# Six-block perceiver kernel: where the layer-norm factors are made, which engine squares the queries, and extra products on TensorE between stages

### What does this kernel compute?

```python
def _layernorm(x, axis=-1, eps=1e-05):
    m = jnp.mean(x, axis=axis, keepdims=True)
    v = jnp.var(x, axis=axis, keepdims=True)
    return (x - m) / jnp.sqrt(v + eps)
...
    x = x + _L0_xattn_ref(_layernorm(x, axis=-1), ctx_512, L0_xattn_Wq, L0_xattn_Wkv_expand, L0_xattn_Wout)
    x = x + _L0_attn_ref(_layernorm(x, axis=-1), L0_attn_g_norm, L0_attn_Wq, L0_attn_Wkv, L0_attn_Wout, L0_attn_g_out)
    x = x + _L0_ffn_ref(_layernorm(x, axis=-1), L0_ffn_Wr, L0_ffn_br, L0_ffn_W1, L0_ffn_W2)
    x = x + _L1_xattn_ref(_layernorm(x, axis=-1), ctx_512, L1_xattn_Wq, L1_xattn_w_kc_q, L1_xattn_w_kc_kv, L1_xattn_W_qr, L1_xattn_W_kr, L1_xattn_Wo)
    x = x + _L1_attn_ref(_layernorm(x, axis=-1), L1_attn_Wq, L1_attn_bq, L1_attn_Wk, L1_attn_bk, L1_attn_Wv, L1_attn_bv)
    x = x + _L1_ffn_ref(_layernorm(x, axis=-1), L1_ffn_router_w, L1_ffn_gate_w, L1_ffn_up_w, L1_ffn_down_w)
```

```python
        xn = _layernorm(x, g_norm)
        q = xn @ Wq
        kv = xn @ Wkv
        ...
        q = _l2norm(q * SCALE) * s
        k = _l2norm(k) * s
        sim = jnp.einsum('bhid,bjd->bhij', q, k)
        attn = softmax(sim)
        out = einsum(attn, v) @ Wout
        return _layernorm(out, g_out)
```

### Which lines change?

It has these parts:

- `roots` can work on a part of the tiles. The factors of tiles 0 to 14 are made in the preceding stage's last step, before the residual of tile 15 (for the shared-key, feed-forward, causal and routing stages). The factor of tile 15 is made in the stage itself: statistics, then the chain for one tile, after tile 1 is normalised (in routing: after tile 3). The first stage and the folding stage still make all 16 at once.
- In the shared-key attention ScalarE squares the query products from PSUM itself, straight after its copy, and GpSimd's block is gone; a product buffer is free again when the squares are made. VectorE normalises the key ahead of scaling the scores, and TensorE turns the key after `weigh` and not before it.
- TensorE makes extra products of the identity and 512 columns, whose results nobody reads, at starts and ends of stages: 1 at the starts of the shared-key, feed-forward and causal stages, 1 or 3 at ends, 4 at the start of routing and 32 after its counts.
- In the folding stage the wide products (`out_weights`) come ahead of the narrow ones.

The diff, cut (left out: new semaphore names, the remaining copies of the edits of `take`, and one spare PSUM buffer for routing):

```diff
@@ -98,7 +99,7 @@
         self.moments = sb("moments", [P, TILES, 2])
         self.work = sb("moments_work", [P, 8 * TILES])
-        self.root = Root(nc, self.work, TILES)
+        self.factors = self.work[:, 7 * TILES:8 * TILES]
 
@@ -106,15 +107,18 @@
         return self.nc.vector.bn_stats(row(self.stats, t), x)
 
-    def roots(self, engine, semaphore, eps, scale=1.0):
-        link = Link(engine, semaphore, Root.LINKS + 5)
+    def roots(self, engine, semaphore, eps, scale=1.0, tiles=range(TILES), x=None):
+        root = Root(self.nc, self.work, TILES, tiles)
+        link = Link(engine, semaphore, root.links + (3 if x is not None else 2))
         link.tile(0)
-        for t in range(TILES):
+        if x is not None:
+            link(self.nc.vector.bn_stats(self.stats[:, tiles[0], :], x[:, tiles[0], :]))
+        for t in tiles:
             last = self.nc.vector.bn_aggr(self.moments[:, t, :], self.stats[:, t, :])
         link(last)
         eps = self.consts[:, C_LN + eps:C_LN + eps + 1]
-        link(self.nc.vector.tensor_scalar(self.work[:, 0:TILES], self.moments[:, :, 1], scale, eps, ALU.mult, ALU.add))
-        self.factors = self.root(link)
+        link(self.nc.vector.tensor_scalar(root.v, self.moments[:, tiles.start:tiles.stop, 1], scale, eps, ALU.mult, ALU.add))
+        root(link)
         link.end()
@@ -155,10 +159,12 @@
     MAGIC = 0x5F3759DF
 
-    def __init__(self, nc, work, n=1):
-        self.nc, self.n = nc, n
+    def __init__(self, nc, work, n=1, columns=None):
+        columns = range(n) if columns is None else columns
+        self.nc, self.n = nc, len(columns)
+        self.links = self.LINKS if self.n == 1 else self.LINKS + 3
         self.v, self.guess, self.y0, self.a, self.y1, self.y2, self.b, self.y3 = (
-            work[:, k * n:(k + 1) * n] for k in range(8))
+            work[:, k * n + columns.start:k * n + columns.stop] for k in range(8))
 
@@ -346,7 +352,14 @@
                     keep_busy(2)
 
+            def keep_busy(products):
+                for n in range(products):
+                    nc.tensor.matmul(ps_o[:, :], ident, consts[:, 0:512], start=True, stop=True)
+
+            if not cross:
+                keep_busy(1)
             run_steps(pe, step, -2, TILES, 2, TILES - 3)
+            nc.tensor.matmul(ps_k[:, :], ident, consts[:, 0:512], start=True, stop=True)
 
@@ -441,7 +454,8 @@
             for s, n in made:
                 dve.wait_ge(s, n)
-            moments.roots(dve, dve_roots, EPS_LN)
+            if cross:
+                moments.roots(dve, dve_roots, EPS_LN)
 
@@ -474,7 +488,10 @@
                 nc.vector.tensor_tensor(row(x_sb, t), row(x_sb, t), ps_out[:, 0:DIM], ALU.add).then_inc(x_ready, 1)
                 dve.wait_ge(x_ready, t + 1)
-                moments.take(t, row(x_sb, t))
+                if not isinstance(t, int) or t < TILES - 2:
+                    moments.take(t, row(x_sb, t))
+                elif t == TILES - 2:
+                    moments.take(t, row(x_sb, t)).then_inc(taken, 1)
 
@@ -502,8 +519,17 @@
                 if live(0):
                     softmax_tail(i)
+                if isinstance(i, int) and i == TILES:
+                    dve.wait_ge(xn_ready, TILES)
+                    dve.wait_ge(taken, 1)
+                    if cross:
+                        moments.roots(dve, dve_next, EPS_LN2, 1.0 + LN_EPS, ALL_BUT_LAST)
+                    else:
+                        moments.roots(dve, dve_next, EPS_LN, 1.0, ALL_BUT_LAST)
                 if live(-1):
                     residual(i - 1)
+                if isinstance(i, int) and i == -1 and not cross:
+                    moments.roots(dve, dve_roots, EPS_LN, 1.0, LAST, x_sb)
 
@@ -564,7 +590,7 @@
                 if g == 0:
                     pe.wait_ge(s["xnT_ready"], t + 1)
-                wait_count(pe, s["q_ready"], 4 * t + g - 1)
+                wait_count(pe, s["squares_ready"], 4 * t + g - 1)
                 for h in range(PER):
@@ -624,6 +650,11 @@
                 last.then_inc(s["out_made"], 1)
 
+            def keep_busy(products, bank=ps_out):
+                for n in range(products):
+                    nc.tensor.matmul(bank[:, :], ident, consts[:, 0:512], start=True, stop=True)
+
+            keep_busy(1)
             pe.wait_ge(s["ones_ready"], 1)
@@ -636,7 +667,6 @@
                 if live(1):
                     queries(i + 1, 1 - u, 2)
-                    turn_keys(i + 1)
                 if live(2):
@@ -644,6 +674,7 @@
                     weigh(i - 1, 1 - u)
                 if live(1):
+                    turn_keys(i + 1)
                     queries(i + 1, 1 - u, 3)
@@ -653,6 +684,7 @@
 
             run_steps(pe, step, -2, TILES, 2, TILES - 3)
+            keep_busy(3, ps_q[0])
 
@@ -663,6 +695,9 @@
                 nc.scalar.copy(qT[:, :, g, :].rearrange("p b (h q) -> p h b q", h=PER),
                                ps_q[g % 2][:, :].rearrange("p (h b q) -> p h b q", h=PER, b=TB)).then_inc(s["q_ready"], 1)
+                nc.scalar.activation(qT_squared[:, :, g, :].rearrange("p b (h q) -> p h b q", h=PER),
+                                     ps_q[g % 2][:, :].rearrange("p (h b q) -> p h b q", h=PER, b=TB), ACT.Square)\
+                  .then_inc(s["squares_ready"], 1)
 
@@ -712,16 +747,6 @@
 
             run_steps(act, step, -2, TILES, 2, TILES - 3)
-
-        @block.gpsimd
-        def _(pool):
-            def step(i, u, live):
-                for g in range(GROUPS):
-                    pool.wait_ge(s["q_ready"], 4 * i + g + 1)
-                    nc.gpsimd.tensor_tensor(qT_squared[:, :, g, :], qT[:, :, g, :], qT[:, :, g, :], ALU.mult)\
-                      .then_inc(s["squares_ready"], 1)
-
-            run_steps(pool, step, 0, TILES - 1, 0, TILES - 1, 1)
 
@@ -797,25 +820,34 @@
                 out_link.end()
                 dve.wait_ge(s["x_ready"], t + 1)
-                moments.take(t, row(x_sb, t))
+                if not isinstance(t, int) or t < TILES - 2:
+                    moments.take(t, row(x_sb, t))
+                elif t == TILES - 2:
+                    moments.take(t, row(x_sb, t)).then_inc(s["taken"], 1)
 
             def step(i, u, live):
                 if live(2):
                     normalise(i + 2)
+                if isinstance(i, int) and i == TILES + 1:
+                    dve.wait_ge(s["xn_ready"], TILES)
+                    dve.wait_ge(s["taken"], 1)
+                    moments.roots(dve, s["dve_next"], EPS_LN, 1.0, ALL_BUT_LAST)
                 if live(-2):
                     out_statistics(i - 2)
                 if live(0):
                     scores_turned(i)
                 if live(-2) or live(0) or live(1):
                     all_roots(i, live)
+                if live(1):
+                    normalise_keys(i + 1)
                 if live(0):
                     scale(i)
-                if live(1):
-                    normalise_keys(i + 1)
                 if live(-2):
                     residual(i - 2)
                 if live(0):
                     softmax_tail(i)
+                if isinstance(i, int) and i == -1:
+                    moments.roots(dve, s["dve_roots"], EPS_LN2, 1.0 + LN_EPS, LAST, x_sb)
 
@@ -915,6 +947,11 @@
                     route(i + 1)
 
+            def keep_busy(products):
+                for n in range(products):
+                    nc.tensor.matmul(ps_out[:, :], ident, consts[:, 0:512], start=True, stop=True)
+
+            keep_busy(1)
             run_steps(pe, step, -1, TILES, 2, TILES - 2)
@@ -992,6 +1027,8 @@
                 if live(1):
                     choose(i + 1)
+                if isinstance(i, int) and i == -1:
+                    moments.roots(dve, s["dve_roots"], EPS_LN, 1.0, LAST, x_sb)
 
@@ -1088,19 +1125,18 @@
                 last.then_inc(s["a_made"], 1)
 
+            for pair in range(2):
+                for n in range(2):
+                    out_weights(pair, n)
             for g in range(2):
-                out_weights(g, 0)
+                out_weights(2 + g, 0)
                 first_products(g, range(0, half // 2))
-                out_weights(g, 1)
+                out_weights(2 + g, 1)
                 first_products(g, range(half // 2, half)).then_inc(s["r1_made"], 1)
-            second_products(0)
-            for n in range(2):
-                out_weights(2, n)
-            second_products(1)
-            third_products(0)
-            for n in range(2):
-                out_weights(3, n)
-            third_products(1)
+            for g in range(2):
+                second_products(g)
+            for g in range(2):
+                third_products(g)
             pe.wait_ge(s["last_ready"], 2)
@@ -1572,6 +1612,10 @@
                     shift_last(t, u)
                     turn_exps(t, u, 3)
+                if isinstance(t, int) and t == TILES:
+                    dve.wait_ge(s["xn_ready"], TILES)
+                    dve.wait_ge(s["taken"], 1)
```

(20 more changed lines are left out.)

### What does the profiler show before the change?

The page is one execution under the profiler, slowest core; times in us unless marked ns, Lnnn a source line. Parts: engine busy times, 40 slices in busy tenths (PEclk is TensorE's granted clock), DMA queues, the critical chain, the costliest instruction groups (busy, mean ns, idle before and its releaser), DMA issues. The chain is left out here.

```text
span 1359.6 us, 32882 instructions
## 1 busy us (share of the span) xinstructions
PE 1194.1 (88%) x12727; PEld 937.0 (69%) x12728; DVE 791.5 (58%) x1938; ACT 494.9 (36%) x1442; POOL 294.1 (22%) x361
## 2 busy tenths in 40 slices
PE   3999799999999958999979999999949997629997
PEld 1777577777777648888776777777638886516665
DVE  3788655465565445555228888888837997402221
ACT  0666332232232212211026556555515764102221
POOL 0400031121122100000233555555310000042222
PEclk9999899999999988999769999999979998559999
DMA  8200000000000009100101111111146000122221
GB/s 254 91 0 0 1 1 1 0 0 0 0 0 0 0 7 297 22 0 0 32 9 27 49 48 47 47 47 46 36 172 217 0 0 4 59 79 39 40 40 16
DMA packets 54223, 58.78 MB, mean 43 GB/s; under 512 B 12176, under 2 KB 46096, under 8 KB 53520
## 3 DMA queue, kind: packets, MB, share of 16 engines
q1 hardware_dynamic: 50080, 53.67, 14.0%
q0 software_dynamic: 4080, 4.22, 1.6%
HBM read 48.38 MB, written 10.41 MB: 43 GB/s over the span
## 5 line engine op out<-in xcount | busy, mean ns | idle before, releaser
L1444 ACT ACTIVATE xattn_exps<-xattn_ps_s,xattn_top 128x256 f32<-128x256 f32 x256 | 118.0, 475 | 77.8 <-DVE xattn_top L1509 77.8
L721 POOL TENSOR_TENSOR attn_qT_squared<-attn_qT 128x512 f32<-128x512 f32 x64 | 67.1, 1048 | 344.0 <-ACT attn_qT L664 344.0
L571 PEld LDWEIGHTS attn_ps_q<-attn_xnT,w_b_q 128*128 128x128 f32 x1024 | 120.6, 195 | 23.9 <-issue 14.1
L571 PE MATMUL attn_ps_q<-attn_xnT,w_b_q 128*128 128x128 f32 x1024 | 127.6, 281 | 0.0
L623 PE MATMUL attn_ps_out<-w_b_o,attn_oT 128*128 128x256 f32 x512 | 116.3, 386 | 8.7 <-ACT attn_oT L683 5.2
L623 PEld LDWEIGHTS attn_ps_out<-w_b_o,attn_oT 128*128 128x128 f32 x512 | 98.2, 194 | 23.6 <-issue 6.0
L664 ACT COPY attn_qT<-attn_ps_q 128x512 f32<-128x512 f32 x64 | 37.3, 582 | 165.3 <-PE attn_ps_q L571 165.3
L1516 DVE STREAM_TRANSPOSE xattn_expsT<-xattn_exps 128x1024 f32<-128x1024 f32 x64 | 79.4, 1241 | 21.7 <-ACT xattn_exps L1444 21.7
L1506 DVE TENSOR_REDUCE xattn_raw_top<-xattn_ps_s 128x4 f32<-128x1024 f32 x64 | 77.8, 1216 | 14.0 <-PE xattn_ps_s L1356 13.9
L1381 PE MATMUL xattn_ps_o<-all_d_b,xattn_ctxT 128*128 128x256 f32 x256 | 63.9, 406 | 16.4 <-POOL xattn_ctxT L1285 16.2
L1356 PE MATMUL xattn_ps_s<-xattn_kT,xattn_qT 64*32 64x256 f32 x2048 | 69.5, 381 | 2.9 <-ACT xattn_exps L1444 2.9
(11 more groups left out here) (284 smaller groups left out, 2457.1 us busy)
## 6 DMA issues: line engine op xcount, KB each, us to landing
xattn_inverse<-xattn_inverse_rows SPq DMA_DIRECT2D x32, 256.0 KB, 4.1
all_c<-in_ctx SPq DMA_DIRECT2D x64, 64.0 KB, 1.9
moe_gate<-in_f_gate SPq DMA_DIRECT2D x8, 512.0 KB, 7.6
moe_up<-in_f_up SPq DMA_DIRECT2D x8, 512.0 KB, 7.4
moe_down<-in_f_down SPq DMA_DIRECT2D x8, 512.0 KB, 9.8
sorted_x<-all_zeros SPq DMA_DIRECT2D x1, 2944.0 KB, 13.8
experts_x_in<-sorted_x SPq DMA_DIRECT2D x23, 128.0 KB, 2.4
all_x<-in_x SPq DMA_DIRECT2D x4, 512.0 KB, 9.9
```

Of the source, the lines that this page charges most:

```text
L571: last = nc.tensor.matmul(ps_q[g % 2][:, h * P:(h + 1) * P], wq[:, c, head * DH:(head + 1) * DH], xnT[u][:, c, :], start=(c == 0), stop=(c ...
L721: nc.gpsimd.tensor_tensor(qT_squared[:, :, g, :], qT[:, :, g, :], qT[:, :, g, :], ALU.mult)\
L1444: nc.scalar.activation(exps[g % 2][:, nkeys * k:nkeys * (k + 1)], ps_s[g % 2][:, nkeys * k:nkeys * (k + 1)], ACT.Exp, bias=top[u][:, n:n + ...
```

### What were the times without the change?

| | |
|---|---|
| median of 3 runs (lowest, highest) | 1362.37 us (1360.64, 1362.51) |
| the profiled execution: its own time, span | 1361.74 us, 1359.6 us |
| mean granted TensorE clock | 0.936 |
| busy: TensorE, weight loads, VectorE, ScalarE, GpSimd | 88%, 69%, 58%, 36%, 22% |

### What happened to the run time?

New time over old: 0.9673, so faster.

The changed kernel took 1317.93 us (median of 4 runs, 1316.9 to 1319.93) against 1362.44 us for the kernel before (median of 4 runs on the same occasions, 1360.64 to 1365.62): a ratio of 0.9673, with a 95% interval of 0.965 to 0.9695, so 44.5 us less. The profiled execution took 1319.93 us, with a span of 1318.1 us, 41.5 us less than the span of before.

What follows compares the result with a forecast made beforehand. TensorE was taken to bound the kernel in the shared-key attention, busy for 279.19 of 305 us. The terms 20 + 16 - 3 + 5 + 1 - 2 gave 37 us less: 1325 us, range 1311 to 1339 us.

Steps and rivals of the forecast that it cites:

- The wait for the key: Shared-key attention: TensorE's wait for VectorE's normalised key, 19.9 us over 15 tiles, goes whole, 20 us less.
- Three edits act on this wait: Shared-key attention: GpSimd out saves some 1.5 us per tile, key skips 0.69 us of scaling, turning comes a group later.
- ScalarE has room for the squares: Shared-key attention: ScalarE gets about 0.6 us more for each of four groups, but is idle most of a tile.
- The danger that the forecast named: Shared-key attention: ScalarE delays output copies by 2.4 us per tile; 16 tiles lose 38 us, kernel near 1364 us.
- four starts lose 4.0 us each: Starts of four stages: making 16 tiles' factors takes 4.0 us with nothing else running; 16 us less.
- the last tile's chain takes 3 us back: Chain for tile 15: some 3 us of VectorE, mostly behind products; 3 us given back in all.
- The clock, 1.6 us at each of three starts: Three stage starts: shorter, filled gaps keep TensorE's clock, about 1.6 us each, 5 us less.
- The 4 extra products at routing's start cost 2 us: Routing: the 4 extra products at the low clock may cost 2 us.
- the 32 behind its counts give nothing: Routing: the 32 run while GpSimd scatters, where the clock is lost again before the experts start; no gain counted.
- Folding, 1 us: Folding stage: the folding order gives perhaps 1 us.

### Why was the prediction right, and where its steps missed?

The prediction was 1325 us with a range of 1311 to 1339 us; the kernel took 1317.93 us, against 1362.44 us before. The direction and the main cause hold, and 37 us less were forecast where 44.5 us were measured. Several terms missed in both directions (the wait was worth 3.4 us more than its term, the starts some 3 us less), so the nearness of the sum is in part luck.

**The main cause of the measured outcome is that TensorE no longer waits for VectorE's chain in the shared-key attention, and what removed the wait is that GpSimd no longer squares the queries.** This stage gave 27.3 of the 41.5 us between the spans. With the squares put back on GpSimd and the key put back in its old order, and all else as changed, the kernel took 1344.98 us and the stage 339.9 us in place of 316.5 us, with a wait for the key of 18.4 us over 15 tiles. With the squares on ScalarE and only the key's order put back the stage took 316.7 us, 0.2 us from the whole gain. With the squares on GpSimd and the new order kept it took 329.5 us. Kept alone, without early factors and extra products, the attention's and the folding's edits brought 1334.4 us against 1363.71 us.

The mechanism is in the rows: a two-input VectorE operation of 0.18 us takes 0.90 to 1.02 us when it is issued during one of GpSimd's squarings, twice in the chain of a tile. In the kernel with both attention edits undone the chain's timeline has 30 such operations, two in each of 15 tiles, lengthened by 22.2 us in sum, close to the 23.2 us that taking the squares off GpSimd gave back there. The changed kernel has none. TensorE waited for the squares themselves only once, for 0.2 us, in the kernel with the squares put back and the new order kept, so it is not their lateness. That VectorE and GpSimd contend is read from these rows; no run gave GpSimd another operation.

Step by step:

- *The wait for the key, 19.9 us, goes whole: 20 us.* The wait went, but the term was sized too low. Undoing both attention edits cost the stage 23.4 us, 1.48 us per tile between the first key and the last, against 1.23 us per tile of wait in that kernel. A likely part of the rest is overlap: in the kernel before, the turning of the key and `weigh` (the product of probabilities and values) start 0.26 us apart after an idle of 1.45 us, and in the changed kernel `weigh` starts 0.07 us before the span of the third group of query products ends. This was read from one tile, no run isolates it, and it is not shown to be the whole rest. One tile of the kernel before:

```profile
319.32 0.33 PE L597 MATMUL attn_ps_kv<-all_consts,attn_k_norm 128*128 128x128 f32 x1 [1.45 <-DVE attn_k_norm L778]
...
319.58 1.14 PE L617 MATMUL attn_ps_o<-attn_probsT,attn_v 32*128 32x512 f32 x8
```

  The stage as a whole fell by 27.3 us. Of the 3.9 us beyond the two edits, 1.7 us are the faster first 32 query products. In the kernel before the granted clock also fell to 0.88 over 230 to 240 us, where it was 1.00 in the changed kernel; what that cost was not measured.
- *Three edits act on this wait:* the squares leave GpSimd, the key is normalised ahead of the scaling, and it is turned a group later. The forecast counted all three as helps and did not rank them. They overlap, and unequally: moving the squares alone gives the stage 23.2 us, the new order of the key alone (the other two edits together) 10.4 us, both 23.4 us. The order alone falls short since VectorE's chain reaches TensorE by a second way, scaled scores, then ScalarE's exponential, then the output copies behind it; with GpSimd squaring and the new order kept, the output projection waited 7.8 us over 14 tiles for these copies, beside 5.2 us at the last tile that the changed kernel has too. The forecast did not see this way.
- *ScalarE has room for the squares.* Right. The squares cost it 0.60 us per group, and its wait for the scaled scores shrank from 45.9 us to 18.1 us over the 16 tiles. The danger that the forecast named, output copies late by 2.4 us per tile, did not come: TensorE was busy for 193.74 of 194 us in the middle of the stage.
- *With the factors made late, four starts lose 4.0 us each, 16 us, and the last tile's chain takes 3 us back: 13 us.* Right for two gaps, ahead of the shared-key attention (5.4 to 1.3 us) and the feed-forward (5.2 to 1.0 us). Ahead of the causal attention the gap fell as well, from 5.2 to 1.1 us, but the stage with its start fell by only 1.9 us. There the statistics and chain for the last tile (986.99 to 989.78 us) stand on VectorE ahead of the query blocks that TensorE needs, and TensorE waited 1.79 us for these, where it had waited 0.49 us at the same product before. That the chain causes the longer wait is read from the order and was not tested. The rows of the changed kernel:

```profile
986.99 0.42 DVE L115 BATCH_NORM_STATS2 all_row_stats<-all_x 128x6 f32<-128x256 f32 x1
...
994.49 0.40 PE L296 MATMUL attn_ps_scores<-all_causal,all_ident 128*128 128x256 bf16 x1 [1.79 <-DVE attn_q_blocks L472]
```

  In routing the term was wrong: with all factors made late again, routing up to its exponentials took 24.2 us against 24.4 us, since 4 extra products of 6.73 us stand ahead of the first transpose. So the four starts brought 4.1 + 4.2 + 1.9 + 0 us, some 10 us, where 13 us were forecast.
- *The clock, 1.6 us at each of three starts.* Right at the first, the shared-key attention: the 32 query products took 3.74 us where they had taken 5.47 us, with a granted clock of 1.00 in place of 0.63 over 158 to 172 us. At the feed-forward it did not come: the 32 first products took 5.11 us after 5.26 us, and that stage became 1.1 us longer. At the causal attention it came and was lost again: the first 16 products took 1.16 + 1.06 us where they had taken 2.08 + 1.91 us, and the granted clock then fell to 0.71 over 990 to 1000 us, behind TensorE's wait.
- *The 4 extra products at routing's start cost 2 us, and the 32 behind its counts give nothing.* The first half is right by size: without any products routing up to its exponentials took 22.2 us in place of 24.4 us. The second half is wrong. The forecast let the clock be lost again between the 32 and the experts. They ran for 29.74 us, until 2.5 us before the experts' first product, and the granted clock was 1.00 over the first 10 us of the experts' stretch (1174 to 1184 us), where it was 0.67 in the kernel before (1214 to 1224 us) and 0.64 in the kernel without extra products (1174 to 1184 us). The experts took 142.3 us in place of 144.8 us, and 145.3 us without the products.
- *Folding, 1 us.* It took 40.7 us in place of 41.6 us, and 37.6 to 40.8 us in the seven kernels with the edit. But the latent attention behind it took 318.6 to 323.6 us in these, in place of 317.8 us, and both together 358.1 to 362.2 us against 359.4 us. So no gain of this edit is shown, and no run undid it alone.

The first 10 us of the experts' stretch in the kernel before and in the changed kernel (us, then busy us of PE, PEld, DVE, ACT, POOL, then the granted clock):

```profile
1214.00:1224.00 10.00, 8.60 (x18) 3.94 (x19) 0.69 (x1) 2.53 (x5) 0.00 (x0) 0.67 0.36 51
```

```profile
1174.00:1184.00 10.00, 7.58 (x25) 3.94 (x26) 1.38 (x2) 3.48 (x6) 0.00 (x0) 1.00 0.39 57
```

The timeline of the changed kernel around the experts' start, where the last of the extra products ends at 1173.3 us:

```profile
1172.75 0.59 PE L1686 MATMUL route_ps_unread<-all_consts 128*128 128x512 f32 x1
...
1175.83 0.42 PE L1842 MATMUL experts_ps_x<-all_consts,experts_x_in 128*128 128x128 f32 x2 [2.48 <-DMA experts_x_in<-sorted_x]
```

The Trainium skill, page "TensorE: Matmul & The Clock Gate", section "Why this matters for your kernels", advises against long idle gaps between bursts of products; the traces agree here: with the gap filled up to 2.5 us before the experts the clock stayed up, and they took 2.5 us less.

Left open: whether the extra products pay in sum (1324.88 us without them, 1317.93 us with them, ratios to the kernel before of 0.9704 and 0.9673 with overlapping intervals, spans of 1319.6 and 1318.1 us); and the 1 to 5 us by which stages with the same code differ between kernels. The latent attention took 317.8 to 323.6 us in the eight kernels, though its steady part is the same in all, so a difference of the whole time below some 5 us says little about an edit elsewhere.

### What carries over to other kernels?

When two engines meet, follow a late result down every queue that it enters. A wait that a new order closes at one place can reappear behind another engine's queue, as it did here behind ScalarE's exponential: of 23.4 us of stage time the new order alone recovered 10.4 us, and taking the squares off GpSimd 23.2 us. Before products are added to hold TensorE's clock, look at what stands right behind them: at the head of routing they cost 2.2 us and hid 3.9 us that the early factors had won, and in a gap of about 32 us in which TensorE had no other work they shortened the next stage by 2.5 us. Split a joined change by stage, with moments that both traces have, and take differences of identical stages as the noise.

### What did the runs show of the hardware that was not expected?

- A VectorE operation on 18 numbers per partition, 0.18 us by itself, took 0.90 to 1.02 us when issued during a GpSimd operation of 1.04 us, and 15 tiles, of some 19 us each, had two such operations in their chain. With both attention edits undone GpSimd was busy for only 41.92 of 194 us, and taking its work away still shortened the stage by 23.2 us.
- One extra product (128x512, f32), recorded as two instructions, took 1.10 us at the start of the shared-key attention, and four took 6.73 us at the start of routing. The gaps between these stages are now 1.0 to 1.3 us, so one product fills most of one.
- TensorE was busy for 19.46 of 27 us at a granted clock of 0.50 in routing before, with transposes of 128 columns and products of 8 columns, and the clock stayed at its lower level, 1.2 GHz. Behind the four extra products the same pairs of transposes ran in 0.41 us in place of 0.67 us, and took 0.67 us again from the eleventh tile on.
